# First cross attention: the softmax sums taken as products with a row of ones, the outputs turned to tokens, scaled there, turned back and projected by one product

## What was changed

The values get a ninth column of ones for each head, so the product of values and exponentials also yields each head's sum, in the row behind its eight outputs. ScalarE no longer accumulates sums. Per tile, ScalarE copies the outputs (128x512) from the bank of M to SBUF; TensorE turns them to tokens by four transposes into the bank of T; VectorE inverts the 16 sums that now lie in the columns and multiplies the 16 heads by them (128x128); TensorE turns the result back by one transpose; ScalarE copies it out; TensorE projects it by one product with the unpadded Wo. These three uses of the bank of T stand at the ends of three successive steps, behind the outputs. The copies of turned exponentials, all on VectorE before, go to VectorE for even units and to ScalarE for odd ones. The loops of stage A are two steps longer.

```diff
-    [("aq", P), ("ak", P), ("av", P), ("ao", 4 * P), ("abq", 1), ("abk", 1), ("abv", P), ("abo", P)]
+    [("aq", P), ("ak", P), ("av", P), ("ao", P), ("abq", 1), ("abk", 1), ("abv", P), ("abo", P)]
...
-        self.recip, self.rwide = turned_qk[:, 0, :], turned_qk[:, 1, :]
-        self.oP = self.hT[:].rearrange("p (j q) -> p j q", j=4)
+        self.oA, self.oN_A = turned_qk[:, 0, :], turned_qk[:, 1, 0:P]
+        self.oAT = self.hT[:, 0:P]
...
-                    def spread_reciprocals(st, stage, t):
-
-                        pe.wait_ge(*st.widened.done((stage, t)))
-                        reuse(st.T)
-                        key = (stage + " r", t)
-                        bank = st.T.take(key)
-                        for j in range(4):
-                            last = nc.tensor.matmul(bank[:, j * P:(j + 1) * P],
-                                                    st.rwide[:, j * P:(j + 1) * P], ident, start=True, stop=True)
-                        last.then_inc(st.T.fill(key), 1)
...
-                        wo = w("ao").rearrange("p (j d) -> p j d", j=4)
-                        for i in range(NA + 5):
-                            if i >= USE and (i - USE) % 4 == 3:
-                                spread_reciprocals(st, "A", (i - USE) // 4)
+                        for i in range(NA + 7):
                             if i < NA:
...
-                            if 4 + USE <= i < NA + 4 and i % 4 == USE % 4:
+                            if i >= 6 + USE and (i - USE) % 4 == 2:
+                                t = (i - 6 - USE) // 4
+                                pe.wait_ge(*T.emptied(("A on", t)))
+                                product(st, ("A wo", t), [(st.oAT, w("ao"))], cols=P, ring=T)
+                            if i >= 5 + USE and (i - USE) % 4 == 1:
+                                t = (i - 5 - USE) // 4
+                                pe.wait_ge(*T.emptied(("A ot", t)))
+                                turn(st, ("A on", t), lambda n: st.oN_A, n=1)
+                            if i >= 4 + USE and (i - USE) % 4 == 0:
                                 t = (i - 4 - USE) // 4
                                 pe.wait_ge(*M.emptied(("A o", t)))
-                                product(st, ("A wo", t), [(st.oP[:, j, :], wo[:, j, :]) for j in range(4)], cols=P, ring=T)
+                                turn(st, ("A ot", t), lambda g: st.oA[:, g * P:(g + 1) * P])
                             yield ("A", i)
...
-                        for i in range(NA + 5):
+                        for i in range(NA + 7):
+                            if i >= 6 + USE and (i - USE) % 4 == 2:
+                                t = (i - 6 - USE) // 4
+                                if t:
+                                    act.wait_ge(*T.filled(("A wo", t - 1)))
+                                nc.scalar.activation(st.oAT, turned(("A on", t))[:, 0:P], ACT.Copy).then_inc(T.empty(("A on", t)), 1)
+                            if i >= 4 + USE and (i - USE) % 4 == 0:
+                                t = (i - 4 - USE) // 4
+                                act.wait_ge(*M.filled(("A o", t)))
+                                if t:
+                                    act.wait_ge(*T.filled(("A ot", t - 1)))
+                                nc.scalar.activation(st.oA, M.bank(("A o", t)), ACT.Copy).then_inc(M.empty(("A o", t)), 1)
+                            if TURN <= i < NA + TURN and (i - TURN) % 2:
+                                turned_out(("A p", i - TURN), i - TURN, rows=CTX)
                             if i < NA:
-                                t, g = divmod(i, 4)
                                 act.wait_ge(*st.maxima.done(("A", i)))
                                 for n in range(4):
                                     row = st.probs[:, i % 2, n * CTX:(n + 1) * CTX]
-                                    last = nc.scalar.activation(row, row, ACT.Exp, bias=st.nm[:, i % 2, n:n + 1],
-                                                                accum_out=st.sums_of[:, t % 2, 4 * g + n:4 * g + n + 1])
+                                    last = nc.scalar.activation(row, row, ACT.Exp, bias=st.nm[:, i % 2, n:n + 1])
                                 last.then_inc(st.exps.sem, 1)
                             yield ("A", i)
...
-                        def reciprocals(stage, t, u):
-
-                            dve.wait_ge(*st.exps.done((stage, u)))
+                        def normalize(t):
+
+                            key = ("A ot", t)
                             if t:
-                                dve.wait_ge(*st.widened.done((stage, t - 1)))
-                            v.reciprocal(st.rsum[:], st.sums_of[:, t % 2, :]).then_inc(st.reciprocals.sem, 1)
-
-                        def spread_out(stage, t):
-
-                            if t:
-                                dve.wait_ge(*M.emptied((stage + " o", t - 1)))
-                            v.tensor_copy(st.recip, made((stage + " r", t), T)).then_inc(T.empty((stage + " r", t)), 1)
-
-                        def normalize(stage, t):
-
-                            dve.wait_ge(*T.emptied((stage + " r", t)))
-                            dve.wait_ge(*M.filled((stage + " o", t)))
-                            if t:
-                                dve.wait_ge(*T.filled((stage + " wo", t - 1)))
-                            v.tensor_tensor(st.oP.rearrange("p j q -> p (j q)"), M.bank((stage + " o", t)), st.recip, ALU.mult
-                                            ).then_inc(M.empty((stage + " o", t)), 1)
+                                dve.wait_ge(*T.filled(("A on", t - 1)))
+                            src = made(key, T).rearrange("p (h d) -> p h d", h=HEADS)
+                            link(v.reciprocal(st.rsum[:], src[:, :, HD]))
+                            v.tensor_tensor(st.oN_A.rearrange("p (h d) -> p h d", h=HEADS), src[:, :, 0:HD],
+                                            st.rsum[:, :, None].broadcast_to([P, HEADS, HD]), ALU.mult).then_inc(T.empty(key), 1)
...
+                        v.memset(st.vA[0:CTX, :, HD:HD + 1], 1.0)
                         v.tensor_tensor(st.vA[0:CTX, :, 0:HD], kv[0:CTX, P:2 * P].rearrange("p (h d) -> p h d", h=HEADS),
...
-                        for i in range(NA + 5):
-                            if i >= 5 + USE and (i - USE) % 4 == 1:
-                                t = (i - 5 - USE) // 4
+                        for i in range(NA + 7):
+                            if i >= 7 + USE and (i - USE) % 4 == 3:
+                                t = (i - 7 - USE) // 4
                                 if t == 0:
                                     dve.wait_ge(*st.biased.done("A"))
                                 add_tile(("A wo", t), x, t)
                                 if t + 1 < TILES:
                                     dve.wait_ge(*T.emptied(("A wo", t)))
                                     v.bn_stats(st.stats[:, t], x[:, t])
-                            if i >= 4 + USE and i % 4 == USE % 4:
-                                normalize("A", (i - 4 - USE) // 4)
-                            if i >= USE and (i - USE) % 4 == 3:
-                                spread_out("A", (i - USE) // 4)
-                            if TURN <= i < NA + TURN:
+                            if i >= 5 + USE and (i - USE) % 4 == 1:
+                                normalize((i - 5 - USE) // 4)
+                            if TURN <= i < NA + TURN and (i - TURN) % 2 == 0:
                                 u, key = i - TURN, ("A p", i - TURN)
                                 v.tensor_copy(st.probsT[0:CTX, u % 2, :], made(key, T)[0:CTX, :]).then_inc(T.empty(key), 1)
...
-                            if 4 <= i <= NA and i % 4 == 0:
-                                reciprocals("A", (i - 1) // 4, i - 1)
                             yield ("A", i)
...
-                        def widen(stage, t):
-
-                            pool.wait_ge(*st.reciprocals.done((stage, t)))
-                            if t:
-                                pool.wait_ge(*T.filled((stage + " r", t - 1)))
-                            g.tensor_copy(st.rwide.rearrange("p (h r) -> p h r", h=HEADS),
-                                          st.rsum[:, :, None].broadcast_to([P, HEADS, 32])).then_inc(st.widened.sem, 1)
...
-                        for i in range(NA + 5):
-                            if 4 <= i <= NA and i % 4 == 0:
-                                widen("A", (i - 1) // 4)
+                        for i in range(NA + 7):
```

More of the change, by code:

```diff
@@ L252, in __init__ @@
         self.nm = sb("nm" + s, [P, 2, 4])
-        self.sums_of = sb("sums_of" + s, [P, 2, HEADS])
         self.rsum = sb("rsum" + s, [P, HEADS])
@@ L281, in __init__ @@
         self.exps = marks("exps", [("A", u) for u in range(NA)])
-        AD = [("A", t) for t in range(TILES)]
-        self.reciprocals = marks("reciprocals", AD)
-        self.widened = marks("widened", AD)
         self.prepared = marks("prepared", ["A kv"])
```

(2 more changed lines are left out.)

## The computation

```python
def xattn(q, k, v, mask, Wq, bq, Wk, bk, Wv, bv, Wo, bo):       # the first of four blocks
    # 4 batch elements, 512 queries, 77 context rows, width 128, 16 heads of 8
    qh, kh, vh = heads(q @ Wq + bq), heads(k @ Wk + bk), heads(v @ Wv + bv)
    scores = einsum('bhqd,bhkd->bhqk', qh, kh) / sqrt(8) + mask * NEG
    weights = softmax(scores, axis=-1)
    out = einsum('bhqk,bhkd->bhqd', weights, vh)                # heads side by side: 128 wide
    return out @ Wo + bo
x = x + xattn(layernorm(x), ctx, ctx, mask, ...)
x = x + local_attention_layers(x)                               # 2 layers
x = x + autocorrelation(x, ctx, ctx, ...)
x = x + causal_attention_and_experts(x)
```

## The kernel as it stood

| what | us |
|---|---|
| kernel, median of 3 (range) | 1310.75 (1308.0 to 1314.99) |
| the profiled execution, its own time | 1313.42 |
| its span in the trace | 1311.6 |
| PE busy over the span | 1019.3 |
| DVE busy | 770.9 |
| ACT busy | 525.8 |
| POOL busy | 459.1 |
| window 25 to 115 us (stage A of the first round): PE, DVE, ACT busy of 90.0 | 71.70, 67.19, 49.17 |

### Profiler output for the unedited kernel

The page is one execution under the profiler, slowest core; times in us unless marked ns, Lnnn a source line. Parts: engine busy times, 40 slices in busy tenths (PEclk is TensorE's granted clock), DMA queues, the critical chain, the costliest instruction groups (busy, mean ns, idle before and its releaser), DMA issues. The chain is left out here.

```text
span 1311.6 us, 22230 instructions
## 1 busy us (share of the span) xinstructions
PE 1019.3 (78%) x7903; PEld 640.5 (49%) x7903; DVE 770.9 (59%) x2308; ACT 525.8 (40%) x1482; POOL 459.1 (35%) x577
## 2 busy tenths in 40 slices
PE   4886898789787878963887897789887688961994
PEld 2553565367444423351553565457644433341894
DVE  6877963784444593165886873695344594262343
ACT  1752663465211104710762574376211103720773
POOL 6115621760321102435313831461130101425584
PEclk9998998999878697975998898999988687975998
DMA  5000100300001000016000100210000000013223
GB/s 203 2 2 17 34 10 0 97 22 6 19 0 64 1 1 1 1 71 215 9 10 12 36 13 1 81 34 10 0 19 34 31 1 0 2 67 101 58 67 115
DMA packets 26704, 48.18 MB, mean 37 GB/s; under 512 B 6605, under 2 KB 18001, under 8 KB 25184
## 3 DMA queue, kind: packets, MB, share of 16 engines
q1 hardware_dynamic: 24064, 42.48, 10.3%
q0 software_dynamic: 2528, 4.24, 1.0%
HBM read 31.72 MB, written 8.51 MB: 31 GB/s over the span
## 5 line engine op out<-in xcount | busy, mean ns | idle before, releaser
L671 PE MATMUL ps<-place,hT 128*128 128x512 f32 x224 | 127.2, 676 | 31.5 <-DVE normal L1382 29.4
L1663 POOL TENSOR_SCALAR small<-mv 128x4 f32<-128x4 f32 x32 | 7.3, 229 | 310.8 <-DVE mv L1261 310.8
L1714 POOL TENSOR_TENSOR rn<-rn,mhalf 128x8 f32<-128x8 f32 x64 | 112.7, 1761 | 5.3
L1069 ACT ACTIVATE probs<-probs,nm 128x77 f32<-128x77 f32 x256 | 88.3, 346 | 58.2 <-DVE nm L1353 58.0
L1546 DVE TENSOR_REDUCE region<-ps 128x2 f32<-128x768 f32 (+3 forms) x88 | 91.8, 1121 | 12.5 <-PE ps L948 12.5
L662 PE MATMUL ps<-cs,probs 128*77 128x128 f32 (+1 forms) x512 | 77.0, 281 | 20.2 <-ACT probs L1097 8.4
L662 PEld LDWEIGHTS ps<-cs,probs 128*77 128x77 f32 (+1 forms) x512 | 60.7, 147 | 50.3 <-issue 20.3
L1216 ACT ACTIVATE probs<-ps 128x1024 f32<-128x1024 f32 (+3 forms) x44 | 28.4, 707 | 141.9 <-PE ps L971 141.9
L1558 DVE COPY region<-ps 64x512 f32<-64x512 f32 x32 | 22.0, 689 | 97.8 <-PE ps L984 97.3
L971 PE MATMUL ps<-region 32*128 32x128 f32 (+3 forms) x512 | 75.0, 520 | 2.9 <-DVE region L1548 2.8
L1778 POOL TENSOR_SCALAR_AFFINE_SELECT probs<-probs 128x256 f32<-128x256 f32 x44 | 17.6, 407 | 164.9 <-ACT probs L1216 163.9
(11 more groups left out here) (268 smaller groups left out, 2474.0 us busy)
## 6 DMA issues: line engine op xcount, KB each, us to landing
region<-region SPq DMA_DIRECT2D x56, 130.0 KB, 2.3
place<-weights SPq DMA_DIRECT2D x4, 1668.0 KB, 10.9
region<-down_in SPq DMA_DIRECT2D x2, 2064.0 KB, 8.7
place<-constants SPq DMA_DIRECT2D x2, 2048.0 KB, 8.0
place<-up_in SPq DMA_DIRECT2D x2, 2048.0 KB, 7.9
region<-rows SPq DMA_DIRECT2D x39, 65.0 KB, 1.9
region<-routed SPq DMA_DIRECT2D x8, 256.0 KB, 4.7
wt<-weights SPq DMA_DIRECT2D x2, 640.0 KB, 6.0
```

Source lines behind the costliest of these rows:

```text
L671: last = nc.tensor.matmul(bank[0:rows, 0:cols], lhsT, rhs, start=(i == 0), stop=(i == len(terms) - 1))
L1069: last = nc.scalar.activation(row, row, ACT.Exp, bias=st.nm[:, i % 2, n:n + 1], accum_out=st.sums_of[:, t % 2, 4 * g + n:4 * g + n + 1])
L1714: g.tensor_tensor(rn, rn, mhalf[:, 0:8], ALU.pow).then_inc(st.norms.sem, 1)
```

## Expected

In-order TensorE, waiting on the single bank for turned data, was taken to set the pace. Overlapped tiles add 18 us, the drain 2, lighter exponentials and weights return 2: 1328 us, 8 times in 10 between 1300 and 1343.

## Timing with the edit

Change in run time: +0.74%.

The changed kernel takes 1323.54 us (median of 5 runs, 1311.55 to 1324.85), the kernel before 1310.75 us (5 runs on the same chips, 1305.31 to 1314.99). The ratio is 1.0074, 95% interval [1.0038, 1.0109]: the change costs 0.7%.

The account below looks back on a forecast made before the run.

Parts of the forecast that it names:

- TensorE's order and the single bank set the pace: First attention: in-order TensorE paces the alternating elements; waits for the single bank's copies make most of 7.5 us extras per tile.
- 2.4 us were forecast: First attention: TensorE's extra work in a tile's eight steps falls from about 4.6 to about 2.2 us.
- an extra use behind the turning waits within its step: First attention: three extra bank uses per tile each wait for a 0.69 us copy, making such steps 2.5 to 2.9 us.
- ScalarE's new copies, behind the other element's exponentials: First attention: three new copies queue behind four exponentials of 346 ns, adding about 1 us once per tile.
- A tile's eight steps at 22.5 us: First attention: six steps 16 to 17 us, stall 1 us, other two 4.5 us; 3 us more per tile.
- Three overlapped tiles with 3 us each in each of two rounds, 18 us: First attention: 3 us more per tile, over three overlapped tiles in two rounds, makes 18 us.
- 18 + 2 us: First attention: 18 us from overlapped tiles in two rounds, plus 2 us for the drain's two further steps.
- 2 us given back by shorter exponentials and smaller weights: Exponentials without their sum readings, together with smaller weights, give back 2 us.
- The strongest way to the other side: Copies hide behind the other element's work, 2.4 us saved in each of eight tiles: 1292 us; faster by over 0.5%: 0.20.

## Review

### Why the prediction was right in direction and range, and where its sum was off

The main cause of the outcome, 0.7% slower, is that the change put three extra uses a tile, in three successive steps, into the one PSUM bank that the turned exponentials also pass through, and gave two of the new copies in that cycle to ScalarE, which reaches them late. TensorE works in order, so its waits in the first round's stage A rose from 11.3 to 19.0 us while its work fell by 2.9 us; stage A, the first attention, grew from 86.7 to 91.7 us in the first round and to 90.8 us in the second. About 1.7 us of that in each round is a stretch at a lower granted clock, which the kernel before does not have there; why the clock fell is not shown. With the extra uses in a bank of their own, in stage A alone, the stage fell to 79.2 us and the kernel to 1293.1 us; with only ScalarE's two copies on VectorE to 85.7 us and 1303.3 us; with both to 72.6 us and 1281.3 us. With TensorE's granted clock at 1.00 in each, eight steps (a tile of both elements) take 19.67 us before, 21.97 in the changed kernel, 17.13 with the bank, 19.56 with the copies moved and 14.99 with both. These cures take away more than the change added, because the kernel before also had two extra uses in that bank; what a bank of its own would have brought there was not run.

The steps of the prediction, one by one:

- That TensorE's order and the single bank set the pace, and not busy time: right. VectorE lost 15.2 us of work in the first round's stage and the stage grew. TensorE's own work in eight steps fell by 1.9 us (16.4 to 14.5 at a clock of 1.00), where 2.4 us were forecast.
- That an extra use behind the turning waits within its step for a copy of about 0.7 us: right. Such waits rose from 2.3 us to 6.9 us, some 0.4 us each. Putting the extra uses at the head of the next step took them to 0.3 us, but the turning then waited for the readers of the extra uses instead, and all waits together fell only from 19.0 to 17.2 us; the stage grew to 96.7 us, with TensorE's work at a lower granted clock.
- That ScalarE's new copies, behind the other element's exponentials, add about 1 us once per tile: right in mechanism, too small. TensorE waited 9.0 us for them over four tiles, 2.25 us for each, also ahead of the outputs, where the prediction named no wait.
- A tile's eight steps at 22.5 us in place of 19.5: near. From the 15th to the 23rd of the maxima (VectorE ends one in each step of an element, 32 in a round) they took 21.97 us at a granted clock of 1.00 (19.67 before), and the next eight 23.66 us at 0.86. The clock was no term of the prediction.
- Three overlapped tiles with 3 us each in each of two rounds, 18 us: this is the step that failed, by their number. A round holds two. From the 15th to the 31st of the maxima, the two tiles in full flow, the changed kernel took 45.6 us against 39.3, 6.3 us more: twice 2.3 us and the 1.7 us of the lower clock. Ahead of them, from the 12th to the 15th, it took 3.4 us less (4.5 against 7.9), for the new uses begin a step later than the spreading did; the rest of the stage, with the drain (the steps that come after the last scores), took 2.0 us more. In the second round these are 6.2 more, 3.4 less and 2.0 more. The terms of 18 + 2 us thus measured 9.7 us.
- 2 us given back by shorter exponentials and smaller weights: 0.5 us came. The first maxima stood at 27.97 us (27.63 before); the first 12 took 16.1 us (15.9) in the first round and 15.2 us (15.9) in the second, and ScalarE went on idling for maxima.

In all the two stages lost 9.2 us in place of 18. The kernel lost 12.8 us, and the 3.6 us beyond stage A are in no trace; that 1328 us stood only 4.5 us above the measured 1323.54 is in part luck. The strongest way to the other side, the copies hidden behind the other element's work, was to end at 1292 us. With the bank of its own the kernel took 1293.1 us, but TensorE still waited 8.7 us there in the first round for ScalarE's two copies, so the nearness of the two times does not bear out that sum.

The Trainium skill, "Perfetto Trace Analysis", section "Matmuls", advises that independent groups of matmuls rotate through different PSUM banks, so that the copy out of one overlaps the products of the next. The traces agree: a further bank for the extra uses, lent from the scores, was worth 12.6 us of 91.7 in stage A's first round.

### What to carry to other kernels

Count how often a step passes through a PSUM bank, not only how long the engines are busy: on an engine that works in order, each further pass waits for the reader of the pass before, and moving the passes to the head of the next step mostly changed who waits (17.2 us in all against 19.0). Ask of every copy that frees such a bank which engine makes it and what stands ahead of it in that engine's order; an engine with idle time can still be late. Before a change that shifts work between engines, look whether a bank of another use can be lent for the stage, and only for the stage: lent for the whole program it cost 44 us here (1337.5 against 1293.1).

### What the runs showed of the hardware that was not expected

- The granted clock of TensorE in stage A differs between kernels that do the same products. In the first round it was 0.96 in the changed kernel and 0.97 with the own bank, but 0.86 with the extra uses moved to the head of the next step and 0.85 with all turned copies on VectorE, where TensorE's work took 69.2 and 68.7 us in place of 62.3. The kernel before, with other products, had 1.00. In the changed kernel it was one stretch: from 70.57 to 83 us TensorE was busy 7.9 of 12.4 us at 1.00, from 84 to 90 us the clock was 0.50, the lower of its two levels, and eight steps took 1.7 us more than the same eight before them. The sum of the waits does not order these clocks: it was 19.0 us at 0.96, and 17.2 us at 0.86. Why the clock fell is not shown.
- The mean time of an instruction hid a gain of pace: in the kernel before, exponentials with sum readings started 0.34 us apart (57.94, 58.28 and 58.62 us), those without are four in 1.11 us, at 346 and 348 ns each. Only the timeline shows it.
